# A four-layer language-model tower: layer-norm statistics taken column by column in the stages before, and the capacity layer's dropped tokens put back inside the gather

**Trace summary.** One profiled execution on the slowest core, in us unless ns is written; L12 is line 12 of the kernel. 1 busy time (PEld: TensorE's weight loads), 2 busy tenths in 40 slices (PEclk: granted clock), 3 DMA queues, 4 the chain that ended last, 5 costly groups with the idle time before them and its releaser, 6 DMA issues. The chain is left out here.

```text
span 1645.9 us, 29346 instructions
## 1 busy us (share of the span) xinstructions
PE 957.6 (58%) x9380; PEld 750.3 (46%) x9381; DVE 855.2 (52%) x3037; ACT 475.9 (29%) x1486; POOL 538.6 (33%) x596
## 2 busy tenths in 40 slices
PE   0398646747792699992380423436523599996221
PEld 0266545624682588872250422325421377774111
DVE  3766345345399333335533366355569567775332
ACT  0222323423372222221030021211110378884000
POOL 4222204233461000000356203520000477774774
PEclk9999867868696555555595555657755699998555
DMA  6000001110300200005131121275015144443112
GB/s 173 0 0 1 0 26 43 43 34 21 86 4 1 65 15 12 12 7 147 61 98 42 42 65 28 67 218 160 8 44 91 52 130 132 132 135 85 53 51 61
DMA packets 131256, 100.61 MB, mean 61 GB/s; under 512 B 32576, under 2 KB 117441, under 8 KB 130881
## 3 DMA queue, kind: packets, MB, share of 16 engines
q1 hardware_dynamic: 115008, 66.08, 14.7%
q0 software_dynamic: 16128, 32.99, 7.6%
HBM read 72.82 MB, written 26.21 MB: 60 GB/s over the span
## 5 line engine op out<-in xcount | busy, mean ns | idle before, releaser
L1104 POOL DMA_INDIRECT L_ffn_c_og<-L_ffn_o_dram,L_ffn_dest x160 | 152.4, 953 | 118.6 <-PEq L1095 54.8
L2677 POOL DMA_INDIRECT L_ffn_x_xg<-L_ffn_xn_dram,L_ffn_who x160 | 153.0, 956 | 99.7 <-POOLq L2509 51.2
L768 POOL IOTA L_ffn_sort_iota_e<- 128x8 f32 (+1 forms) x3 | 0.4, 144 | 367.3 <-POOLq L1860 266.0
L2700 PE MATMUL L_ffn_x_p_h<-L_ffn_wgu,L_ffn_x_xgt 128*128 x320 | 101.9, 443 | 0.0
L2804 DVE SCALAR_TENSOR_TENSOR L_ffn_x_hid<-L_ffn_x_sg,L_ffn_x_gate,L_ffn_x_p_h 128x128 f32<-128x128 f32 x160 | 55.6, 347 | 55.2 <-ACT L_ffn_x_sg L2757 53.9
L1133 DVE TENSOR_TENSOR h<-h,L_ffn_c_og 128x128 f32 x96 | 28.3, 294 | 83.4 <-DMA L_ffn_c_og<-L_ffn_o_dram,L_ffn_dest 83.2
L991 POOL DMA_INDIRECT L_ffn_x_xg<-L_ffn_xn_dram,L_ffn_who x48 | 46.3, 964 | 58.7 <-POOLq L987 36.4
L1660 DVE TENSOR_TENSOR a1s_rr<-a1s_p_c,a_kv 32x128 f32<-32x128 f32 x96 | 27.0, 290 | 72.1 <-PE a1s_p_c L1748 67.5
L1707 ACT ACTIVATE a1s_uu<-a1s_p_c 32x128 f32<-32x128 f32 x128 | 32.7, 266 | 103.6 <-PE a1s_p_c L1765 103.3
L2700 PEld LDWEIGHTS L_ffn_x_p_h<-L_ffn_wgu,L_ffn_x_xgt 128*128 128x128 f32 x320 | 55.7, 194 | 13.4 <-issue 0.8
L2752 ACT ACTIVATE L_ffn_x_xgt<-L_ffn_x_p_t 128x128 f32<-128x128 f32 x160 | 32.0, 293 | 95.5 <-PE L_ffn_x_p_t L2693 95.5
(11 more groups left out here) (523 smaller groups left out, 2710.0 us busy)
## 6 DMA issues: line engine op xcount, KB each, us to landing
L_ffn_o_dram<-L_ffn_x_ob SPq DMA_DIRECT2D x104, 128.0 KB, 1.8
L_ffn_wgu<-in_L_ffn_Wg SPq DMA_DIRECT2D x1, 5120.0 KB, 18.1
L_ffn_wgu<-in_L_ffn_Wu SPq DMA_DIRECT2D x1, 5120.0 KB, 32.2
L_ffn_xn_dram<-L_ffn_xn SPq DMA_DIRECT2D x4, 1024.0 KB, 5.7
L_ffn_wd<-in_L_ffn_Wd SPq DMA_DIRECT2D x4, 1024.0 KB
L_ffn_x_xg<-L_ffn_xn_dram,L_ffn_who POOLq DMA_INDIRECT x248, 2.6
L_ffn_w2a<-in_L_ffn_W SPq DMA_DIRECT2D x5, 512.0 KB, 11.0
L_ffn_c_og<-L_ffn_o_dram,L_ffn_dest POOLq DMA_INDIRECT x160, 2.5
```

The costliest lines, as they stand in the source:

```text
L1104: g.indirect_dma_start(out=og[:, u, r, :], out_offset=None, in_=o_dram, in_offset=bass.IndirectOffsetOnAxis(ap=dest_c[:, n:n + 1], axis=0) ...
L2677: g.indirect_dma_start(out=xg[:, t % DEEP, u, :], out_offset=None, in_=xn_dram, in_offset=bass.IndirectOffsetOnAxis(ap=route.who[:, U * t ...
L2700: nc.tensor.matmul(p_h[u][:, 0:2 * H], xgt[:, t % 2, u, :], wgu[:, expert(pe, experts, t, u)].rearrange("c e n -> c (e n)"), start=True, s ...
```

**Timings so far.**

| what | value |
|---|---|
| time, median of 3 runs | 1648.2 us |
| time of the profiled execution | 1647.93 us |
| span of the profiled execution | 1645.9 us |
| busy: TensorE / VectorE / ScalarE / GpSimd | 957.6 / 855.2 / 475.9 / 538.6 us |
| mean granted TensorE clock | 0.698 of full speed |
| indirect gathers in `combine_block` (L1104) | 160, mean 953 ns |
| table loads of ScalarE ahead of the square root (L122) | 6, 1283 ns each |

**Computes.**

```python
def _layernorm(x, axis=-1, eps=1e-05):
    m = jnp.mean(x, axis=axis, keepdims=True)
    v = jnp.var(x, axis=axis, keepdims=True)
    return (x - m) / jnp.sqrt(v + eps)
...
            keep = pos < C
            dest = jnp.where(keep, a * C + pos, N * C)
...
            gathered = o[jnp.minimum(dest, N * C - 1)]
            w = vals.reshape(BTK) * keep.astype(x.dtype)
            y_flat = jax.ops.segment_sum(gathered * w[:, None], token, num_segments=BT)
            contrib = jax.ops.segment_sum(w, token, num_segments=BT)
            y_flat = jnp.where(contrib[:, None] <= 1e-12, x_flat, y_flat)
```

**Patch.**

`Constants` gets a tile `stats` for the statistics of `h`. Five stages fill it behind their additions to `h`: the dense layer, `combine_block` (when nothing runs beside it), the householder solve, the end of layer 2's attention (whose one addition becomes four) and the rope attention. Seven layer norms (`L0_ffn`, `a1`, `L1_ffn`, `a2`, `L2_ffn`, `a3`, `L3_ffn`) use it in place of `bn_stats` of their own; the other norms are as they were. The work on the lost tokens becomes a function that `combine_block` calls at the head of its VectorE program. Call sites that only gain `stats=K.stats` are cut to one.

```diff
@@ -96,10 +96,12 @@
     return row.unsqueeze(1).to_broadcast([row.shape[0], tiles, row.shape[1]])
 
 
-def layer_norm_block(nc, name, src, dst, gamma=None, beta=None, scale=None, beside=None):
+def layer_norm_block(nc, name, src, dst, gamma=None, beta=None, scale=None, beside=None, stats=None):
 
     with Space(nc) as s:
-        stats = s.sb(name + "_stats", [T, B, 6])
+        known = stats is not None
+        if not known:
+            stats = s.sb(name + "_stats", [T, B, 6])
         mean = s.sb(name + "_mean", [T, B])
         gap = s.sb(name + "_gap", [T, B])
         var = s.sb(name + "_var", [T, B])
@@ -128,12 +130,11 @@
 
             @block.vector
             def _(v):
-                for b in range(B):
-                    last = nc.vector.bn_stats(stats[:, b, :], src[:, b, :])
-                last.then_inc(own, 1)
-                v.wait_ge(own, 1)
-
-                chain = Own(v, own, 1)
+                chain = Own(v, own)
+                if not known:
+                    for b in range(B):
+                        last = nc.vector.bn_stats(stats[:, b, :], src[:, b, :])
+                    chain.done(last)
                 nc.vector.tensor_tensor(mean[:], stats[:, :, 1], stats[:, :, 4], ALU.add)
                 nc.vector.tensor_tensor(gap[:], stats[:, :, 1], stats[:, :, 4], ALU.subtract)
                 chain.done(nc.vector.tensor_tensor(var[:], stats[:, :, 2], stats[:, :, 5], ALU.add))
@@ -224,6 +225,7 @@
     def __init__(self, nc, s):
         self.nc = nc
         self.h = s.sb("h", [T, B, D])
+        self.stats = s.sb("h_stats", [T, B, 6])
         self.ident = s.sb("ident", [T, T])
         self.ones = s.sb("ones", [T, T])
         self.up_to = s.sb("up_to", [T, T])
@@ -550,6 +552,10 @@
                     v.wait_ge(y_ps, b + 1)
                     nc.vector.tensor_tensor(K.h[:, bass.ds(2 * b, 2), :], K.h[:, bass.ds(2 * b, 2), :], p_y[p][:, 0:2],
                                             ALU.add).then_inc(y_done, 1)
+                    v.wait_ge(y_done, b + 3)
+                    for u in range(2):
+                        nc.vector.bn_stats(K.stats[:, bass.ds(2 * b + u, 1), :].rearrange("t b n -> t (b n)"),
+                                           K.h[:, bass.ds(2 * b + u, 1), :].rearrange("t b c -> t (b c)"))
 
                 turns(v, PAIRS, turn)
 
@@ -1076,7 +1082,7 @@
                 sequences(v, body, lambda: fetch(0, 0, True), count=TURNS)
 
 
-def combine_block(nc, name, K, route, o_dram, n_seq, beside=None, gated=True):
+def combine_block(nc, name, K, route, o_dram, n_seq, beside=None, gated=True, first=None):
 
 
 
@@ -1114,6 +1120,8 @@
             def _(v):
                 if beside is not None:
                     beside.start(v)
+                if first is not None:
+                    first(v)
                 with v.Fori(0, TURNS) as i:
                     for u in range(2):
                         if beside is not None:
@@ -1134,6 +1142,11 @@
                             ins.then_inc(own, 1)
                         v.wait_ge(own, (2 * i + u + 1) * R)
                         v.sem_inc(used[u], 1)
+                        if beside is None:
+                            for m in range(n_seq):
+                                b = (2 * i + u) * n_seq + m
+                                nc.vector.bn_stats(K.stats[:, bass.ds(b, 1), :].rearrange("t b n -> t (b n)"),
+                                                   K.h[:, bass.ds(b, 1), :].rearrange("t b c -> t (b c)"))
                     if beside is not None:
                         beside.step(v, i, 2)
 
@@ -1248,7 +1261,7 @@
                 sp.dma_start(bbg[:, NH:2 * NH], W["L1_attn_bg"].partition_broadcast(T)).then_inc(loads, 16)
                 sp.dma_start(wo[:], W["L1_attn_Wo_t"].rearrange("(g p) n -> p g n", p=T)).then_inc(loads, 16)
 
-            layer_norm_block(nc, "a1_ln", K.h, xn, beside=first_loads)
+            layer_norm_block(nc, "a1_ln", K.h, xn, beside=first_loads, stats=K.stats)
             householder_projections(nc, K, xn, wkv, wwq, wbg, bbg, loads, kv, wq, bg, ss)
         diagonal_products(nc, K, wq, bg, ss, wt, diag_dram)
         invert_and_attend_ahead(nc, K, kv, wq, wt, diag_dram, inv_dram)
@@ -1674,6 +1687,10 @@
                     v.wait_ge(h_ps, b + 1)
                     nc.vector.tensor_tensor(K.h[:, b, :], K.h[:, b, :], p_h[:, 0], ALU.add).then_inc(h_done, 1)
 
+                def statistics(b):
+                    v.wait_ge(h_done, b + 1)
+                    nc.vector.bn_stats(K.stats[:, b, :], K.h[:, b, :])
+
                 for b in range(B + 2):
                     if 0 <= b - 2:
                         outputs(b - 2)
@@ -1692,6 +1709,8 @@
                     if b < B:
                         for r in range(2):
                             right_side(b, 3, r)
+                    if 0 <= b - 2:
+                        statistics(b - 2)
 
             @block.scalar
             def _(act):
@@ -1891,17 +1910,16 @@
         lost = s.sb(name + "_lost", [T, B])
         held = s.sb(name + "_held", [T, B])
         own = s.sem(name + "_own2")
-        with nc.Block() as block:
-            @block.vector
-            def _(v):
-                chain = Own(v, own)
-                chain.done(nc.vector.tensor_tensor(contrib[:], route.gate[:, :, 0], route.gate[:, :, 1], ALU.add))
-                nc.vector.tensor_scalar(lost[:], contrib[:], 1e-12, None, ALU.is_le)
-                chain.done(nc.vector.tensor_scalar(held[:], contrib[:], 1e-12, None, ALU.is_gt))
-                chain.done(nc.vector.tensor_tensor(route.gate[:], route.gate[:], per_row(held[:], P), ALU.mult))
-                chain.done(nc.vector.tensor_tensor(xn[:], xn[:], per_row(lost[:], D), ALU.mult))
-                chain.done(nc.vector.tensor_tensor(K.h[:], K.h[:], xn[:], ALU.add))
-        combine_block(nc, name + "_c", K, route, o_dram, 2)
+        def lost_tokens(v):
+            chain = Own(v, own)
+            chain.done(nc.vector.tensor_tensor(contrib[:], route.gate[:, :, 0], route.gate[:, :, 1], ALU.add))
+            nc.vector.tensor_scalar(lost[:], contrib[:], 1e-12, None, ALU.is_le)
+            chain.done(nc.vector.tensor_scalar(held[:], contrib[:], 1e-12, None, ALU.is_gt))
+            chain.done(nc.vector.tensor_tensor(route.gate[:], route.gate[:], per_row(held[:], P), ALU.mult))
+            chain.done(nc.vector.tensor_tensor(xn[:], xn[:], per_row(lost[:], D), ALU.mult))
+            chain.done(nc.vector.tensor_tensor(K.h[:], K.h[:], xn[:], ALU.add))
+
+        combine_block(nc, name + "_c", K, route, o_dram, 2, first=lost_tokens)
     end_of_layer(nc)
 
 
@@ -2113,8 +2131,15 @@
         with nc.Block() as block:
             @block.vector
             def _(v):
-                nc.vector.tensor_tensor(K.h[:], K.h[:], y[:], ALU.add).then_inc(own2, 1)
-                v.wait_ge(own2, 1)
+                for q in range(4):
+                    nc.vector.tensor_tensor(K.h[:, 4 * q:4 * q + 4], K.h[:, 4 * q:4 * q + 4], y[:, 4 * q:4 * q + 4],
+                                            ALU.add).then_inc(own2, 1)
+                for b in range(B):
+                    if b % 4 == 0:
+                        v.wait_ge(own2, b // 4 + 1)
+                    last = nc.vector.bn_stats(K.stats[:, b, :], K.h[:, b, :])
+                last.then_inc(own2, 1)
+                v.wait_ge(own2, 5)
     end_of_layer(nc)
 
 
@@ -2250,6 +2275,10 @@
                                             ALU.add).then_inc(done, 1)
                     if not last:
                         rotated(b + 1, 1 - p)
+                    v.wait_ge(done, b + 2)
+                    for u in range(2):
+                        nc.vector.bn_stats(K.stats[:, bass.ds(2 * b + u, 1), :].rearrange("t b n -> t (b n)"),
+                                           K.h[:, bass.ds(2 * b + u, 1), :].rearrange("t b c -> t (b c)"))
 
                 v.wait_ge(loads, 128)
                 for k in range(3):
@@ -2876,7 +2905,7 @@
                 router.load(sp)
                 sp.dma_start(corr[:], W["L3_ffn_bias_corr"].partition_broadcast(T)).then_inc(corr_in, 16)
 
-            layer_norm_block(nc, name + "_ln", K.h, xn, beside=first_loads)
+            layer_norm_block(nc, name + "_ln", K.h, xn, beside=first_loads, stats=K.stats)
             def rest_loads(sp):
                 for part in range(0, T, H - T):
                     sp.dma_start(wd1[part:part + H - T], W["L3_ffn_Wd"][:, T:H, :].rearrange("e p n -> p e n")
```

More of the change, by code:

```diff
@@ L2064, in first_loads @@
             sp.dma_start(lb[:], W["L2_attn_ln_b"].partition_broadcast(T)).then_inc(loads, 16)
-        layer_norm_block(nc, "a2_ln", K.h, xn, beside=first_loads)
+        layer_norm_block(nc, "a2_ln", K.h, xn, beside=first_loads, stats=K.stats)
         with nc.Block() as block:
@@ L2175, in first_loads @@
                 sp.dma_start(to, source).then_inc(loads, 16)
-        layer_norm_block(nc, "a3_ln", K.h, xn, beside=first_loads)
```

(1 more changed line is left out.)

**Effect.** Run time went down by 0.79%.

| what | before | after |
|---|---|---|
| time, median of 4 runs | 1649.24 us | 1633.5 us |
| ratio of the times, 95% interval | | 0.9921 (0.99 to 0.9941) |
| time and span of the profiled execution | 1647.93, 1645.9 us | 1637.33, 1635.5 us |
| busy VectorE, GpSimd | 855.2, 538.6 us | 857.8, 539.9 us |
| indirect gathers of `combine_block`, mean | 953 ns | 966 ns |

The kernel became faster by 0.8%: by the ratio 13.0 us (1649.24 x 0.0079; its interval gives 9.7 to 16.5 us), where 18.6 us were forecast. The medians of the table lie 15.7 us apart; the ratio is used throughout.

A forecast was written before the change was run, and what follows sets the result against it. The prediction took VectorE, working alone around each layer norm, as the bound there. Norms 14.8 us plus dropped tokens 5.4 less table loads 1.6 gave 18.6 us saved: 1629.6 us, range 1625.5 to 1634.5.

The forecast's parts named there:

- The gain in the norms, less the last columns: Seven norms lose 22.3 us of `bn_stats`; last statistics behind each producer's last addition return 7.5 us, leaving 14.8 us.
- The fifth, behind layer 2's attention: At the end of layer 2's attention all 16 statistics come back, some 3.3 us, so that norm gains nothing.
- Statistics of earlier columns fall into idle time: Idle time takes them: 2.63 us in the solve, 1.37 in the rope attention, 0.8 ahead of each gather row.
- A table load shows at four norms, 0.4 us each: At four norms a 1.28 us table load outlasts the 1.0 us chain to the variance: 1.6 us lost in all.
- a microsecond of it is a microsecond of the program: Around a layer norm VectorE works alone and other engines wait at the block's edge, so its time counts fully.
- The dropped tokens run beside the first landings of the gather: In layer 1, lost-token work moved inside the gather's block runs beside the first landings: 5.4 us saved.
- The buffers did absorb VectorE's delay: In layer 1's gather, two buffers of four rows absorb the rest of the lost-token work, within the 5.4 us saved.

**Why the change gave 13 us where 18.6 were forecast.**

The direction was right, and the size was too high by 5.6 us. The main cause of the gain is the statistics off the norms' critical path: with the work on the dropped tokens (those that no expert kept) put back ahead of the gather, so that only the statistics were moved, the kernel ran at 0.9939 of the time before, which is 10.0 of the 13.0 us. What the forecast missed is what the moved and shortened work then met. Three such places cost 7.9 us by their stages, and a run that took all three away was 6.6 us faster than the changed kernel by the ratios; a fourth, of 1.2 us, is read from the traces.

- *The gain in the norms, less the last columns: 14.8 us.* Right, somewhat low. From a producer's last addition to the norm's first operation on the statistics the seven norms lost 2.57, 2.40, 2.91, 3.22, -0.08, 2.40 and 2.72 us, in sum 16.1. The fifth, behind layer 2's attention, gained nothing, as forecast: all its statistics come back there.
- *Statistics of earlier columns fall into idle time.* Right. VectorE's idle time ahead of its next operation shrank, from 2.63 to 2.31 us in the solve and from 1.37 to 0.56 in the rope attention, and the solve as a whole kept its length (190.85 and 190.84 us).
- *A table load shows at four norms, 0.4 us each.* Right in kind: VectorE waits 0.55 us for the square root there, where it waited 0.28: 0.27 us each, 1.1 in all.
- *Around a norm nothing overlaps, so "a microsecond of it is a microsecond of the program."* Wrong; this is the step that failed. The norm's block has other work in it, the loads of the next stage, that VectorE used to outlast. In the capacity layer the sync engine spends 5.28 us on one issue; with the norm shorter it ended 2.1 us after VectorE and set the block's end. In a run with that load moved to a later block the stage took 2.0 us less. In the rope attention the norm now ended before the loads had landed, VectorE's three products slipped by 1.41 us onto GpSimd's wide addition, and took 5.04 us instead of 0.96. Holding GpSimd back by one wait returned 3.2 us; letting the products run ahead returned 3.7. In the householder attention TensorE now waits 0.93 us for the last weights, and by its third column it is 1.2 us later behind the norm than before, in the changed kernel and, within 0.2 us, in all four experiments.
- *The dropped tokens run beside the first landings of the gather: 5.4 us saved.* Too high. The gather did start 5.87 us earlier, but the two wide operations beside it stretched its second and third row from 0.94 to 1.95 and 2.02 us, and from the first operation on the dropped tokens to the next norm's table load the gain was 3.9 us (51.01 to 47.13). Without those operations it takes 44.8. The buffers did absorb VectorE's delay, as forecast; what was priced at zero was GpSimd's.

Added up from the traces: 16.1 + 3.9 - 2.2 (capacity norm, with its table load) - 3.9 (rope attention, with its) - 1.2 (householder attention) - 0.5 (the other two table loads) - 0.3 (a later start of a scaling in layer 2) = 11.9 us, beside 13.0 by the ratio with an interval of 9.7 to 16.5. It is a sum of the places that were read and not of the whole program: the spans of the two profiled executions differ by 10.4 us.

Two of the losses are collisions between VectorE and GpSimd. The Trainium skill, "SBUF — State Buffer", section "Who interferes with whom", says that the two engines share a pair of ports as an exclusive lock, which whoever comes first keeps for its whole instruction; `tensor_scalar` can take it in a two-port mode, and an instruction with two SBUF inputs contends with a GpSimd instruction that reads SBUF. The trace of the rope attention agrees: GpSimd's addition (4.48 us) started at 1077.72, and the `tensor_scalar` product that started 0.03 us behind it took 4.54 us, where the other two took 0.27 and 0.38. The gathers fit as well: each of the two that started while one of VectorE's two-input operations (2.29 us) ran ended 0.8 us after it, and that operation lost nothing. The same section infers that `tensor_tensor`, the operation here, leaves the writing of descriptors alone; whether the gathers waited for that all the same, or with the reading of their row numbers, no run here shows.

The trace before already had such a pair, and the forecast did not look for it: in layer 2's attention VectorE's copy `a_pick` took 5.58 us beside a GpSimd addition of 4.51 that started with it. After the change the addition starts 2.6 us later, and the copy takes 1.22. That gains nothing: before, TensorE's sums in the same block ended at 931.99, 1.4 us after the copy. Before, then after:

```profile
925.02 4.51 POOL L2071 TENSOR_TENSOR a_y<-a_xn,a_fb 128x2048 f32<-128x2048 f32 x1 [12.91 <-ACTq L2067]
925.02 5.58 DVE L2076 COPY a_pick<-ident 16x2048 f32<-16x2048 f32 x1 [0.52 <-PEq L115]
```

```profile
916.58 1.22 DVE L2094 COPY a_pick<-ident 16x2048 f32<-16x2048 f32 x1 [0.52 <-PEq L117]
...
919.16 4.51 POOL L2089 TENSOR_TENSOR a_y<-a_xn,a_fb 128x2048 f32<-128x2048 f32 x1 [12.37 <-DMA a_lb<-in_L_attn_ln_b]
```

Left open: layer 0's attention, which the change does not touch, took 112.6 us before, 114.5 after, and between 112.8 and 114.6 in the four experiments, at a granted TensorE clock between 0.90 and 0.93 where it was read, with TensorE busy for 88.6 us before and 90.5 after. In layer 2's attention 32 multiplications took 7.19 us at a granted clock of 0.50 (1.2 GHz) before, after and in the profiled run without the wide operations, and 4.08 to 4.81 us at 0.77 to 0.92 in the profiles of the other three experiments. No edit here explains either, and nothing shows what decides it. Neither belongs to a side of the sum; the single time of 1627.84 us with GpSimd's addition held back is 2.4 us shorter by the second.

**What to carry to other kernels.**

When work is taken out of a block, ask which engine ends the block then, and what the next block waits for: queue issues and landings that were hidden have their own end times in the timeline, and the gain stops there. When work is moved beside another engine, it need not be free even where no semaphore joins the two, as VectorE beside GpSimd showed here: look in the trace for a pair that already overlaps and is longer than alone. A wait that keeps the short operation ahead of the long one can be faster than no wait; here it gave 3.2 us.

**What the runs showed of the hardware.**

How long an issue on the sync engine's queue took depended in the capacity layer on where it stood. The bias load of 16 KB took 5.28 us to issue right behind the first expert weights; moved into the sorting block, behind another load, it took 0.43. The load of 2 MB right behind the second weights took 5.24 there, and 5.28 in the changed kernel. Sync engine's queue, kernel with the bias load moved:

```profile
764.35 0.71 SPq L965 DMA_DIRECT2D L_ffn_w2a<-in_L_ffn_W  x1
765.11 5.24 SPq L967 DMA_DIRECT2D L_ffn_b2a<-in_L_ffn_b  x1
770.39 0.43 SPq L959 DMA_DIRECT2D L_ffn_b1a<-in_L_ffn_b_t  x1
```
